# Eight-core sandwich layer (block attention and ternary FFN): slots, LayerNorm steps, resident weights and sweep order rearranged

## The diff under test

Each O-stage slot moves from step 4s to step 4s + 1, and the rest of the O stage (statistics, residual, LayerNorm 3, stores) is spread over the steps so that an engine takes up what another produced a step earlier. The reciprocal and the diagonal of 1/sum are made at the start of the next slot. LayerNorm 1's loads, statistics, normalization and stores are spread over steps 2 to 23 of a chunk, the transposed reads start at step 26. The weight tiles of the first four steps stay in SBUF for all chunks, and the ring has four buffers, the fourth in `q8`. In SP's queue of the O stage, the transposed reads stand at three instead of four per block, for two row blocks instead of three; the third follows behind the last load of the stage. The sweep's first two weight groups are run over pairs of row blocks: both groups for row blocks 0 and 1, then for 2 and 3, and so on; the visits are placed anew to fit.

```diff

@@ -32,13 +32,17 @@
 
 NSLOT = 20
 SLOT_QKV = {(5 * s) // 3: s for s in range(NSLOT)}
-SLOT_O = {4 * s: s for s in range(NSLOT)}
-
-
-LN1_STATS = {7: 0, 9: 1, 15: 2, 17: 3}
-LN1_NORM = {8: 0, 10: 1, 16: 2, 18: 3}
-LN1_STORE = {9: 0, 11: 1, 17: 2, 19: 3}
-F_TR = 24
+SLOT_O = {4 * s + 1: s for s in range(NSLOT)}
+
+
+LN1_STATS = {2: 0, 7: 1, 14: 2, 19: 3}
+LN1_RSTD = {3: 0, 8: 1, 15: 2, 20: 3}
+LN1_NORM = {4: 0, 9: 1, 17: 2, 22: 3}
+LN1_STORE = {5: 0, 10: 1, 18: 2, 23: 3}
+F_TR = 26
+
+STEPS = [(g, 2 * p + i) for p in range(4) for g in range(2) for i in range(2)]
+STEPS += [(g, rb) for g in range(2, 11) for rb in range(8)]
@@ -171,6 +175,9 @@
     VT = tile(r2, 8192, 3)
     wo = r1
 
+
+    res = [tile(r1, 2048, 12 + i) for i in range(4)]
+    ws = [tile(wst, 2048, i) for i in range(3)] + [q8.bitcast(BF16)]
     w0 = [tile(wst, 2048, i) for i in range(3)] + [
         tile(r2, 2048, 4 + i) for i in range(8)]
     x2b = ln1T[1].bitcast(F32)
@@ -369,24 +377,29 @@
                 for n in range(48):
                     if F_TR <= n < F_TR + 16:
                         transpose_ln1(1, [n - F_TR])
-                    e.wait_ge(s_w0[n % W0S], 16 * (n // W0S + 1))
-                    e.dma_start(wbf_h[n], w0[n % W0S]
-                                ).then_inc(s_w0s[n % W0S], 16)
+                    if n >= 4:
+                        i, j = divmod(n - 4, W0S)
+                        e.wait_ge(s_w0[j], 16 * (i + 1))
+                        e.dma_start(wbf_h[n], w0[j]).then_inc(s_w0s[j], 16)
                 for c in range(1, NCH):
                     for f in range(48):
-                        n = 48 * c + f
                         if F_TR <= f < F_TR + 16 and c + 1 < NCH:
                             transpose_ln1(c + 1, [f - F_TR])
-                        if n < 51:
-
-                            e.wait_ge(s_qkv, n - 3)
-                            e.wait_ge(s_w0s[n - 48], 16 * 5)
-                        else:
-                            e.wait_ge(s_qkv, n - 2)
+                        if f < 4:
+                            continue
+                        i = 44 * (c - 1) + f - 4
+                        if i < 3:
+
+                            e.wait_ge(s_qkv, 38 + i)
+                            e.wait_ge(s_w0s[i], 16 * 4)
+                        elif i >= 4:
+                            lc, lf = divmod(i - 4, 44)
+                            e.wait_ge(s_qkv, 48 * (lc + 1) + lf + 5)
                         if c == 1:
-                            e.wait_ge(s_w0s[f % W0S], 16 * (f // W0S + 1))
-                        e.dma_start(tile(wst, 2048, n % 3), wbf_h[f]
-                                    ).then_inc(s_wst[n % 3], 16)
+                            e.wait_ge(s_w0s[(f - 4) % W0S],
+                                      16 * ((f - 4) // W0S + 1))
+                        e.dma_start(ws[i % 4], wbf_h[f]).then_inc(
+                            s_wst[i % 4], 16)
 
                 def load_xg(cb):
                     if cb >= 3:
@@ -424,10 +437,11 @@
                         e.wait_ge(s_sc, 128)
                         e.wait_ge(s_pv, 128)
                     if cb >= 20:
-                        i = 4 * (cb - 20)
-                        transpose_ln3(i // 16, range(i % 16, i % 16 + 4))
-                e.wait_ge(s_omm, 128)
-                for rb in range(3, 8):
+                        for i in range(3 * (cb - 20), min(3 * (cb - 19), 32)):
+                            transpose_ln3(i // 16, [i % 16])
+                for rb in range(2, 8):
+                    if rb == 3:
+                        e.wait_ge(s_omm, 128)
                     if rb == 7:
                         e.wait_ge(s_x2a, 32)
                     transpose_ln3(rb, range(16))
@@ -501,25 +515,27 @@
                                 ).then_inc(s_wo, 16)
 
                 for n in range(48):
-                    if n >= W0S:
-                        e.wait_ge(s_qkv, n - W0S + 1)
-                        e.wait_ge(s_w0s[n % W0S], 16 * (n // W0S))
-                    e.dma_start(w0[n % W0S], wqkv_h[n]
-                                ).then_inc(s_w0[n % W0S], 16)
-                    if n in (12, 13):
-                        load_x(n - 8)
-                    if n in (22, 24):
-                        load_x(6 + (n - 22) // 2)
+                    i, j = divmod(n - 4, W0S)
+                    if n < 4:
+                        e.dma_start(res[n], wqkv_h[n]).then_inc(s_res[n], 16)
+                    else:
+                        if i:
+                            e.wait_ge(s_qkv, n - W0S + 1)
+                            e.wait_ge(s_w0s[j], 16 * i)
+                        e.dma_start(w0[j], wqkv_h[n]).then_inc(s_w0[j], 16)
+                    if n in (15, 17, 25, 27, 35, 37):
+                        load_x(4 + (15, 17, 25, 27, 35, 37).index(n))
                 for c in range(1, NCH):
-                    if c + 1 < NCH:
-                        load_x(4 * c + 4)
-                        load_x(4 * c + 5)
                     for f in range(48):
                         if (c, f) in VISIT_Q:
                             load_tile(VISIT_Q[c, f])
-                        if c + 1 < NCH and f in (9, 11):
-                            load_x(4 * c + 6 + (f - 9) // 2)
-                        if c == 6 and f == 2:
+                        if c + 1 < NCH and f in (6, 11):
+                            load_x(4 * c + 6 + f // 11)
+                        if c + 2 < NCH and f in (18, 23):
+                            load_x(4 * c + 8 + f // 23)
+                        if c == 7 and f == 5:
+
+                            e.wait_ge(s_qkv, 340)
                             for j in range(12, 16):
                                 load_wo(j)
                         if c == 7 and f == 3:
@@ -597,6 +613,20 @@
                 def slot(ca, s):
                     a = 16 * ca + s
                     p = a % 2
+                    if 1 <= s < 17:
+
+                        a1 = a - 1
+                        q = a1 % 2
+                        e.wait_ge(s_exp, a1 + 1)
+                        then(e.reciprocal(rec[q], sums[q]))
+                        if a1 >= 2:
+                            e.wait_ge(s_pt, a1 - 1)
+                        e.tensor_tensor(
+                            tile(diag, 512, q).rearrange(
+                                "p (g cc) -> p g cc", g=4),
+                            ident.unsqueeze(1).broadcast_to([128, 4, 128]),
+                            rec[q].broadcast_to([128, 4, 128]), ALU.mult
+                        ).then_inc(s_diag, 1)
                     if s < 16:
 
                         e.wait_ge(s_sc, a + 1)
@@ -628,19 +658,6 @@
                                 ps[5].rearrange(
                                     "p (i a h s) -> p a i s h", i=2, a=2,
                                     h=16)[:, par, :, :, :]).then_inc(s_aev, 1)
-                    if s < 16:
-
-                        e.wait_ge(s_exp, a + 1)
-                        then(e.reciprocal(rec[p], sums[p]))
-                        if a >= 2:
-                            e.wait_ge(s_pt, a - 1)
-                        e.tensor_tensor(
-                            tile(diag, 512, p).rearrange(
-                                "p (g cc) -> p g cc", g=4),
-                            ident.unsqueeze(1).broadcast_to([128, 4, 128]),
-                            rec[p].broadcast_to([128, 4, 128]), ALU.mult
-                        ).then_inc(s_diag, 1)
-
                 def sum_w(w):
                     e.tensor_reduce(acc[:, w:w + 1],
                                     absacc[:, 44 * w: 44 * w + 44], AX.X,
@@ -674,14 +691,24 @@
                 def o_step(m):
 
                     cb = m // 4 - 1
-                    if cb < 0:
+                    k = K_O + 2 * cb
+                    if m % 4 == 0 and cb >= 1:
+                        b, kn = cb - 1, k - 1
+                        e.wait_ge(s_rstd, kn + 1)
+                        if b >= 2:
+                            e.wait_ge(s_l3st[b % 2], 16 * (b // 2))
+                        else:
+                            e.wait_ge(s_l1st[b % 2], 16 * 16)
+                        e.tensor_scalar(tile(l1b, 2048, b % 2), xo[b % 3],
+                                        mean(kn), rstd(kn), ALU.subtract,
+                                        ALU.mult).then_inc(s_ln3, 1)
+                    if not 0 <= cb < 32:
                         return
-                    k = K_O + 2 * cb
                     xb, xx = tile(x2b, 2048, cb % 2), xo[cb % 3]
                     if m % 4 == 0:
                         e.wait_ge(s_oev, 4 * cb + 4)
                         stats(k, xb)
-                    elif m % 4 == 1:
+                    elif m % 4 == 2:
                         e.wait_ge(s_rstd, k + 1)
                         e.tensor_scalar(col(cmr + cb), mean(k), rstd(k), -1.0,
                                         ALU.mult, ALU.mult)
@@ -691,17 +718,8 @@
```

(96 more changed lines are left out.)

## The program it belongs to

```python
# x: (8, 4096, 2048) float32, 16 heads of 128
q, k, v = (x @ w.T).reshape(bs, seqlen, H, HD) for w in (wq, wk, wv)
q = q * HD ** -0.5
scores = einsum('bshd,bstd->bsht', q, k)     # heads against heads, per position
attn = softmax(scores)
out = einsum('bsht,bstd->bshd', attn, v)
out = out.transpose(0, 2, 1, 3).reshape(bs, seqlen, H * HD) @ wo.T

_quantize(w) = clip(round(w / (mean(abs(w)) + 1e-8)), -1, 1)
hidden = sigmoid(x @ _quantize(w1).T) * (x @ _quantize(w2).T)   # w1, w2: (5632, 2048)
ffn = hidden @ _quantize(w3).T                                  # w3: (2048, 5632)

x = x + layernorm(attention(layernorm(x)))
x = x + layernorm(ffn(layernorm(x)))
```

## The kernel as it stood

| | us |
|---|---|
| device time, three runs | 6199.89, 6664.38, 7064.95 (median 6664.38) |
| device time of the profiled execution | 6181.78 |
| its span, slowest core (core 4) | 6180.2 |
| spans of the eight cores | 6098.8 to 6180.2 |
| PE busy | 5641.9 (91%) |
| DVE busy | 1619.0 (26%) |
| ACT busy | 1390.7 (23%) |
| HBM read, written | 695.30 MB, 200.28 MB |

### One profiled run, no edit

How to read it: one execution, slowest core, us unless ns; L and a number is a source line. 1 busy time by engine, 2 the same in 40 slices (tenths; PEclk the granted TensorE clock), 3 DMA queues, 4 the chain that set the end, 5 groups by cost and what they waited for, 6 DMA issues and landing times.

```text
span 6180.2 us, 69713 instructions; the slowest of 8 cores (6098.8 to 6180.2 us)
## 1 busy us (share of the span) xinstructions
PE 5641.9 (91%) x26715; PEld 2587.9 (42%) x27140; DVE 1619.0 (26%) x2347; ACT 1390.7 (23%) x2703; POOL 229.3 (4%) x436
## 2 busy tenths in 40 slices
PE   4778789888998885999999999999999999999998
PEld 1234344343443332444444444444444444444444
DVE  1132343243225564311111112222321011111111
ACT  0033443353332221222222212222221000000000
POOL 1000000000000000000000000000000000000000
PEclk9789999999999998999999999999999999999999
DMA  9977867876875599922222213323332222222221
GB/s 219 168 215 219 245 208 238 241 227 214 242 232 154 161 193 192 189 105 106 101 94 102 103 72 125 124 105 123 118 115 80 89 99 93 99 97 102 99 70 50
DMA packets 309333, 900.17 MB, mean 146 GB/s; under 512 B 157584, under 2 KB 157712, under 8 KB 251152
## 3 DMA queue, kind: packets, MB, share of 16 engines
q1 hardware_dynamic: 214160, 347.24, 23.2%
q0 software_dynamic: 59392, 384.86, 20.3%
q10 hardware_dynamic: 35456, 163.59, 7.1%
HBM read 695.30 MB, written 200.28 MB: 145 GB/s over the span
## 4 chain that ended last, share of the span: by engine, by line
PE 75%; DMA 11%; DVE 5%; SPq 4%; ACT 2%; issue 2%; DVEq 0%; ACTq 0%; POOL 0%; POOLq 0%
PE ps L1084 39%; PE ps L1119 20%; PE ps L976 13%; DMA wst<-wbf 5%; DVE small L566 3%; PE ps L1053 2%; SPq L356 2%; DMA wst<-As 1%; DMA xr<-x 1%; ACT expS L847 1%; SPq L407 1%; DMA qr<-w 1%; SPq L373 1%; DMA ln1s<-l1b 1%; DVE xr L689 1%
## 5 line engine op out<-in xcount | busy, mean ns | idle before, releaser
L976 PE MATMUL ps<-r,wst 128*128 128x512 bf16 x5472 | 1284.2, 390 | 282.0 <-DMA wst<-wbf 141.4
L976 PEld LDWEIGHTS ps<-r,wst 128*128 128x128 bf16 x5616 | 551.0, 100 | 961.3 <-issue 375.7
L1084 PE MATMUL ps<-r,wst 128*128 128x512 bf16 x3763 | 831.0, 379 | 4.1
L731 DVE TENSOR_TENSOR l1b<-ps,smask 128x512 bf16<-128x512 f32 x352 | 243.3, 691 | 1894.6 <-PE ps L1084 1892.0
L1084 PE MATMUL ps<-r,ast 128*128 128x512 bf16 x3013 | 667.5, 379 | 3.1
L1053 PE MATMUL ps<-r,wst 128*128 128x512 bf16 x2003 | 488.2, 402 | 158.3 <-DMA wst<-As 93.7
L932 ACT ACTIVATE smask<-ps 128x512 f32<-128x512 f32 x352 | 210.0, 597 | 1873.7 <-PE ps L1084 1873.7
L1119 PE MATMUL ps<-r 128*128 128x512 fp8e4 x2688 | 582.8, 379 | 0.0
L1084 PEld LDWEIGHTS ps<-r,wst 128*128 128x128 fp8e4 x3840 | 375.8, 98 | 452.7
L1084 PEld LDWEIGHTS ps<-r,ast 128*128 128x128 fp8e4 x3072 | 300.7, 98 | 362.3
L1119 PEld LDWEIGHTS ps<-r 128*128 128x128 bf16 x2688 | 262.9, 98 | 317.3
(11 more groups left out here) (89 smaller groups left out, 4200.0 us busy)
## 6 DMA issues: line engine op xcount, KB each, us to landing
qr<-w POOLq DMA_DIRECT2D x264, 1024.0 KB, 5.6
wst<-wbf SPq DMA_DIRECT2D x336, 512.0 KB, 5.1
hids<-l1b ACTq DMA_DIRECT2D x88, 512.0 KB, 2.6
xr<-x2s POOLq DMA_DIRECT2D x32, 1024.0 KB, 5.3
out<-xr ACTq DMA_DIRECT2D x32, 1024.0 KB
xr<-x POOLq DMA_DIRECT2D x28, 1024.0 KB, 10.8
xr<-x SPq DMA_DIRECT2D x26, 1024.0 KB, 13.6
x2s<-xr ACTq DMA_DIRECT2D x22, 1024.0 KB, 4.2
```

The lines of the kernel that those rows point to most:

```text
L731: e.tensor_tensor(tile(l1b, 512, 4 * (u % 2) + i), ps[4 + n % 3], tile(sigb, 512, n % 2), ALU.mult).then_inc(s_hid, 1)
L976: ins = e.matmul(ps[n % 2], w[:, Dc * 128:(Dc + 1) * 128], ln1T[c % 2][:, Dc * 512:(Dc + 1) * 512], start=(Dc == 0), stop=(Dc == 15))
L1084: ins = e.matmul(ps[4 * which + n % 3], w12s[z % 16][:, Dc * 128:(Dc + 1) * 128], ln3T[rb][:, Dc * 512:(Dc + 1) * 512], start=(Dc == 0), s ...
```

## Expected

TensorE was taken to bound the kernel nearly everywhere, leaving its idle time and lower clock to win. Terms of 15, 85, 55 and 65 us sum to 220 us, from 6199.9 us to 5980 us, range 5910 to 6090.

## Timing with the edit

Change in run time: -4.1%.

The kernel after takes 0.9586 of the time before, 95% interval 0.954 to 0.9633: faster by 4.1%. The fastest run took 5945.33 us, against 6190.62 us before; the profiled execution's span is 5950.4 us. (Medians over all runs are 5961.67 and 6426.75 us; many runs of both kernels and of the experiments had cores at a lower clock throughout, and ratios, stretches and rows leave them out.)

What follows compares the result with a forecast made beforehand.

Steps and rivals of the forecast that it cites:

- The second part of the O stage: O stage, second part: PE waits 94 us for input behind transposed reads; a third of them leaves, gaining 65 us.
- The first part of the O stage: O stage, first part: PE waits 59 us for ACT to empty PSUM; steps now hide the hand-overs, gaining 55 us.
- The QKV stage: Chunks after chunk 0: fourth buffer, 8% fewer loads and moved diagonal remove about half the waits, with some clock: 85 us.
- Around chunk 0: Around chunk 0: DMA engines are busy 0.97 of the time; leaving out four stores frees little, 15 us.
- No stall at the start of the sweep: First sweep steps: second group's weights needed after two row blocks' products instead of eight; no stall of size expected.
- The strongest way to the other side: SP's queue: transposed reads and loads, not buffer depth, set its pace; only 100 us won, 6100 us, within 2% (chance 0.17).

## Looking back

### Why the prediction was right and where it was wrong

The change makes the kernel faster by 4.1% (ratio 0.9586), and what did it is shown for the two large parts. **The fourth weight buffer** is the QKV stage's gain: with three buffers alone put back the stage took 1484 us, against 1393 us after and 1478 us before. **The broken cycle of hand-overs between VectorE and ScalarE** is the gain in the first part of the O stage: 304 us before, 230 us after, 237 us with the diagonal alone put back, 247 us with the O stage's steps alone put back, 304 us with both put back (and LayerNorm 1's places, which don't reach that stage); PE's waits for ScalarE's copies of PSUM there are 53.4 us in 28 pieces both before and with both put back. The rest is 29 us until the first slot of attention and 20 us in the second part of the O stage. (The two parts are told apart here by the first transposed read of LayerNorm 3's result, which gives them 77 and 20 us; by the last slot's scores, where the 304 and 230 us end, it is 73 and 24, since that mark itself moved by a step of 3.5 us.)

The forecast was 5980 us, set beside 6199.9 us, the lowest of the three times known then: 220 us or 3.5% less. Measured were 210 us between the mean spans of the profiled executions (6142.7 and 5932.3 us) and 4.1% by the ratio. Set against the median of the three, 6664.38 us, the same 5980 us would have meant 10.3%, two and a half times what the change does; a change in per cent needs its base beside it.

The sum held by luck, as its errors cancelled: 45 us too much in one term, 14 and 22 us too little in two others. Term by term:

- **The second part of the O stage, 65 us expected: 20 us measured. This step failed.** It took a third of the transposed reads leaving the stage to be worth two thirds of the wait for the projection's input. First, a third did not leave. 48 reads fell in that part before and 36 to 47 after, 42 in the mean: 12 fewer stand in front of input loads, but the third row block's follow behind the last one while the stage still runs. Second, the wait hardly fell, from 94 us before (core 4) to 81 us after (core 2): the input still stood behind reads whose issue takes SP 10 to 18 us a block, and still took up to 34 us to land. The part took 347 us before and 324 us after; with the reads of the first two row blocks left out altogether it took 257 us, and PE's own work is 238 us. With the input issued from GpSimd's queue, away from the reads, it took 342 us, and a wait of 82 us stood at ScalarE, behind weights that took 21.9 us to land instead of 15.7. So the reads are what makes this part long, and the input's place in the queue is not the whole of their price; how that price divides between the queue and the DMA engines stays open.
- **The first part of the O stage, 55 us expected: 77 us measured.** The place was right, a chain of hand-overs with DVE busy for little over half of the time, but the size was read off PE's waits (59 us). The matmuls after each wait also ran slower: the clock was 0.94 there before, and it is 1.00 now. With both hand-overs put back PE was busy for 249 us at a clock of 0.92, and with the O stage's steps alone put back for 224 us at 1.00, for the same matmuls; so about 25 of the 77 us are matmuls that became shorter. The Trainium skill, "TensorE: Matmul & The Clock Gate", Part 1, says that the array's default is the throttled clock and that activity releases it; the clock of 1.00 once most of the waits were gone agrees.
- **The QKV stage, 85 us expected: 85 us measured, for only part of the reasons given.** The fourth buffer, the 8% fewer loads and the diagonal were to share it. The buffer alone is worth 91 us; without the resident tiles the stage took 1389 us, and the diagonal gave 3.5 us, both too small to tell from the 14 us by which the stage moved in a run that changed nothing in it. LayerNorm 1's new places, which the forecast gave nothing, are worth about 29 us while there are four buffers (undone with the diagonal, 33 us). The parts don't add up to 85: with three buffers alone put back the stage is as long as before, as if those places gave nothing. That the late tiles then cover it is likely, but no run shows it.
- **Around chunk 0, 15 us expected: 29 us measured** (40 us less until the first slot, 11 us more until the first matmul). The resident tiles give 16 us of it. The forecast counted only the four stores left out; with them go a fetch of 15 tiles ahead instead of 11, which puts off the first wait for a free buffer, and four loads more at the start, with which the first matmul comes 11 us later. No run tells stores and fetch apart. LayerNorm 1's new places may be another 6 us, as the first matmul came that much later without them; 7 us are put to no part.
- **No stall at the start of the sweep:** right. The sweep took 2431.3 us in both.
- **The strongest way to the other side**, that SP's queue and not the depth of the buffers sets the pace, did not come about in the QKV stage, where depth was the limit. In the second part of the O stage something like it did: the transposed reads set the pace there, and that is the 45 us named first.

### What to carry to other kernels

Where a stage has short waits for another engine, follow the chain of waits through one turn, until the same instruction comes again: if it closes, any one edge taken out gives most of the gain (here 71 us with the O stage's steps moved alone, 57 us with the diagonal moved alone, of 77 us with both), and the second one little. Undone one at a time, each of the two looks nearly worthless (6 and 20 us). A wait for a DMA asks two different questions, whether the transfer was issued too late or takes too long; one more buffer answers the first (91 us in the QKV stage), and another queue did not answer the second (18 us lost in the second part of the O stage). When work is moved out of a stage, count in the trace what is left of it there: 32 of 48 reads were meant to remain, and 42 did. Price such work by a run that leaves it out (67 us here); neither its 5.6 MB nor its place in a queue gave that price.

### What the runs showed of the hardware that had not been expected

Reading LayerNorm's result back by transposing DMAs goes with far more of the DMA engines' time than its bytes: with 42 such reads, 5.6 MB more, the packets of their queue took 145 us more of all 16 engines (248 against 103 us, in which they may wait for each other), and 1 MB loads in another queue took 14.3 us to land instead of 10.6. A fourth buffer for 0.5 MB tiles gave more than the waits it removed: 58 us of waits on one core, and 30 us in matmuls that ran at a clock of 0.97 instead of 0.95. And short waits did not always cost clock: with 21.6 us of them in 247 us it was 1.00, with 53.4 us in 305 us it was 0.92.
